# Short attentions: row maxima subtracted by VectorE on the way from PSUM to SBUF

## The diff under test

VectorE, after the maximum of a slot, adds the negated maxima to the scores itself, reading PSUM and writing SBUF (`probs`). ScalarE takes the exponential in place in `probs`. The stage "shift" is gone from TensorE, with its two matmuls for each slot and its second identity matrix where no distance bias needs one.

```diff
-        nmax = [sb(f"nmax{s}", [P, H], F32R) for s in per]
+        nmax = [sb(f"nmax{s}", [P, H]) for s in per]
...
                 def exponentials(i, g):
                     for s in slots_of(g):
                         act.wait_ge(shifted, count(i, s))
-                        nc.scalar.activation(probs[s][:].rearrange("p (r h) k -> p r (h k)", r=2), ps[s][:, :, 0:RC],
-                                             ACT.Exp).then_inc(probs_ready, 1)
+                        nc.scalar.activation(probs[s][:], probs[s][:], ACT.Exp).then_inc(probs_ready, 1)
...
                         dve.wait_ge(scores_in_psum, count(i, s))
                         nc.vector.tensor_reduce(nmax[s][:].rearrange("p (r h) -> p r h", r=2), scores, AX.X, ALU.max, negate=True).then_inc(max_ready, 1)
+                        dve.wait_ge(max_ready, count(i, s))
+                        nc.vector.tensor_tensor(probs[s][:].rearrange("p (r h) k -> p r h k", r=2), scores,
+                                                nmax[s][:].rearrange("p (r h) -> p r h", r=2).unsqueeze(3).broadcast_to([P, 2, HR, L]),
+                                                ALU.add).then_inc(shifted, 1)
...
-                def subtract_max(i, g):
-                    for s in slots_of(g):
-                        pe.wait_ge(max_ready, count(i, s))
-                        for r in range(2):
-                            m = nc.tensor.matmul(ps[s][:, r, 0:RC], ident_r[:],
-                                                 nmax[s][:, r * HR:(r + 1) * HR].unsqueeze(2).broadcast_to([P, HR, L]),
-                                                 start=False, stop=True, skip_group_check=True)
-                        m.then_inc(shifted, 1)
...
                 in_order({"turn": turn, "latent": project_latent, "turn_latent": turn_latent, "project": project, "scores": scores,
-                          "shift": subtract_max, "turn_probs": turn_probs, "weigh": weigh, "turn_att": turn_att, "out": output})
+                          "turn_probs": turn_probs, "weigh": weigh, "turn_att": turn_att, "out": output})
```

More of the change, by code:

```diff
@@ L85, in attention_phase @@
         ident_b = None if alibi else sb("ident_b", [P, P], BF16)
-        ident_r = sb("ident_r", [P, P], F32R)
+        ident_r = sb("ident_r", [P, P], F32R) if alibi else None
         mask = None if alibi else sb("mask", [P, RC], BF16)
@@ L364, in _ @@
                 act.wait_ge(weights_loaded, 16 * len(loads))
-                nc.scalar.activation(ident_r[:], ident[:], ACT.Copy).then_inc(ident_r_ready, 1)
-                if not alibi:
+                if alibi:
+                    nc.scalar.activation(ident_r[:], ident[:], ACT.Copy).then_inc(ident_r_ready, 1)
+                else:
                     nc.scalar.activation(ident_b[:], ident[:], ACT.Copy).then_inc(ident_b_ready, 1)
@@ L608, in scores @@
                     if i == 0 and g == 0:
-                        pe.wait_ge(ident_r_ready, 1)
                         if alibi:
+                            pe.wait_ge(ident_r_ready, 1)
                             pe.wait_ge(alibi_split, 1)
```

## The program it belongs to

```python
scores = jnp.einsum('bhqd,bhkd->bhqk', q, k) * SCALE
causal = jnp.arange(sq)[:, None] >= jnp.arange(sk)[None, :]
scores = jnp.where(causal[None, None], scores, NEG)
attn = jax.nn.softmax(scores, axis=-1)      # exp(scores - max) / sum
out = jnp.einsum('bhqk,bhkd->bhqd', attn, v)
return out.transpose(0, 2, 1, 3).reshape(b, sq, d) @ Wo.T
```

## Where the time went without the edit

| what | value |
|---|---|
| median of 3 runs | 1827.23 us (1820.3 to 1831.83) |
| profiled execution, its own time | 1832.03 us |
| its span | 1830.3 us |
| mean granted TensorE clock | 0.94 of full speed |
| busy: TensorE, VectorE, ScalarE, GpSimd | 1605.0, 1179.2, 966.6, 611.3 us |
| from 0 to 120 us (xattn0): TensorE, VectorE busy | 97.26, 61.33 us |
| from 236 to 350 us (ffn0a): TensorE, VectorE busy | 79.36, 63.24 us |
| from 1408 to 1546 us (attn1): TensorE, VectorE busy | 113.25, 81.48 us |
| from 1546 to 1690 us (ffn1a): TensorE, VectorE busy | 114.30, 95.11 us |

### Profiler output for the unedited kernel

One profiled execution on the slowest core, in us unless ns is written; L12 is line 12 of the kernel. 1 busy time (PEld: TensorE's weight loads), 2 busy tenths in 40 slices (PEclk: granted clock), 3 DMA queues, 4 the chain that ended last, 5 costly groups with the idle time before them and its releaser, 6 DMA issues. The chain is left out here.

```text
span 1830.3 us, 48623 instructions
## 1 busy us (share of the span) xinstructions
PE 1605.0 (88%) x17399; PEld 1239.7 (68%) x17414; DVE 1179.2 (64%) x2787; ACT 966.6 (53%) x1860; POOL 611.3 (33%) x613
## 2 busy tenths in 40 slices
PE   7967548699679999999999999999996896887898
PEld 4643235467447888888888888888885564565667
DVE  4643837356466687777778777877872664675444
ACT  3534124343147677777777777777774332343342
POOL 3311035311274344334434443443340432432000
PEclk9976779899889999999999999999998998899899
DMA  1110011200324445454545454554542001000110
GB/s 43 30 47 12 11 34 37 90 18 22 91 72 98 122 118 127 121 123 125 131 125 122 122 127 118 130 129 120 126 104 51 12 22 40 15 27 28 66 30 18
DMA packets 101949, 137.52 MB, mean 75 GB/s; under 512 B 27480, under 2 KB 71769, under 8 KB 101342
## 3 DMA queue, kind: packets, MB, share of 16 engines
q1 hardware_dynamic: 101854, 136.22, 29.1%
HBM read 46.97 MB, written 10.49 MB: 31 GB/s over the span
## 5 line engine op out<-in xcount | busy, mean ns | idle before, releaser
L1843 DVE TENSOR_REDUCE xattn_part_max<-xattn_ring 128x1 f32<-128x400 f32 (+1 forms) x1024 | 523.2, 567 | 161.7 <-PE xattn_ring L1964 158.8
L1754 ACT ACTIVATE xattn_expo<-xattn_ps_b 128x512 f32<-128x512 f32 (+1 forms) x832 | 455.2, 599 | 167.7 <-PE xattn_ps_b L1987 126.5
L1964 PE MATMUL xattn_ring<-xattn_k_hi,xattn_q_bd_r 128*128 128x400 f32 (+1 forms) x1024 | 335.7, 384 | 10.1 <-DVE xattn_part_max L1843 8.2
L1987 PE MATMUL xattn_ps_b<-xattn_q_block,xattn_k_block 104*128 104x256 f32 (+1 forms) x1664 | 338.7, 300 | 6.4 <-DMA xattn_k_block<-xattn_k_lo 4.0
L1987 PEld LDWEIGHTS xattn_ps_b<-xattn_q_block,xattn_k_block 104*128 104x128 f32 (+1 forms) x1664 | 280.0, 187 | 36.4 <-issue 11.1
L1661 POOL TENSOR_TENSOR xattn_k_lo<-xattn_k_full,xattn_k_hi 128x400 fp32r<-128x400 f32 (+1 forms) x128 | 138.8, 1084 | 480.8 <-ACT xattn_k_full L1726 476.0
L1964 PEld LDWEIGHTS xattn_ring<-xattn_k_hi,xattn_q_bd_r 128*128 128x128 f32 x1024 | 177.0, 191 | 48.4 <-issue 24.1
L2002 PE MATMUL xattn_ps_o<-xattn_expo,xattn_v 128*32 128x128 f32 x6656 | 209.3, 275 | 0.1
L2002 PEld LDWEIGHTS xattn_ps_o<-xattn_expo,xattn_v 128*32 128x32 f32 x6656 | 174.4, 110 | 45.3 <-ACT xattn_expo L1754 26.7
L1952 PE MATMUL xattn_ring<-xattn_w_kv,xattn_c 128*128 128x128 f32 (+1 forms) x832 | 115.9, 278 | 0.0
L1948 PE MATMUL xattn_ring<-xattn_c,xattn_w_kv 128*128 128x400 f32 (+1 forms) x256 | 109.3, 508 | 1.3 <-DMA xattn_c<-ctxT 1.3
(11 more groups left out here) (415 smaller groups left out, 2624.2 us busy)
## 6 DMA issues: line engine op xcount, KB each, us to landing
xattn_k_block<-xattn_k_hi SPq DMA_DIRECT2D x256, 100.1 KB, 2.2
xattn_c<-ctxT SPq DMA_DIRECT2D x32, 800.5 KB, 4.0
xattn_k_block<-xattn_k_hi SPq DMA_DIRECT2D x256, 100.0 KB, 2.2
xattn_k_block<-xattn_k_lo SPq DMA_DIRECT2D x128, 100.1 KB, 2.2
xattn_k_block<-xattn_k_lo SPq DMA_DIRECT2D x128, 100.0 KB, 2.2
ffn0m_w<-moe_w SPq DMA_DIRECT2D x2, 1024.0 KB, 6.1
ffn1m_w<-moe_w SPq DMA_DIRECT2D x2, 1024.0 KB, 6.1
xattn_x<-x SPq DMA_DIRECT2D x16, 64.0 KB, 2.0
```

The lines of the kernel that those rows point to most:

```text
L1754: nc.scalar.activation(expo[n % EXPOS][0:kn, half * 512:half * 512 + 512], ps_b[0:kn, h % SCORES], ACT.Exp).then_inc(exp_ready, 1)
L1843: nc.vector.tensor_reduce(part_max[:, j, c:c + 1], src[:, 0:CK[c][1]], AX.X, ALU.max).then_inc(first_max, 1)
L1964: nc.tensor.matmul(dst[:, 0:w], q_bd_r[par][:, j * Q:(j + 1) * Q], k_hi[:, a:a + w], start=True, stop=True).then_inc(first_in_psum, 1)
L1987: m = nc.tensor.matmul(ps_b[0:kn, h % SCORES, blk % 2 * BC:(blk % 2 + 1) * BC], k_block[par][:, blk, k0:k0 + kn], q_block[par][:, blk * BC ...
```

## Timing with the edit

Run time went up by 4.4%.

The changed kernel took 1906.26 us (median of 4 runs, 1904.7 to 1909.65) against 1827.18 us before (median of 4): a ratio of 1.0438, 95% interval 1.0402 to 1.0475, some 79 us slower. The profiled execution has a span of 1907.9 us.

The account below looks back on a forecast made before the run. It took a cycle through all engines to bound the four short attentions, not the busiest engine. About 43 us for seven halves of each phase plus perhaps 3 us for first scores led to 1872 us, range 1850 to 1892.

Parts of the forecast that it names:

- The direction and the mechanism: Four short attentions: a cycle through all engines binds them, VectorE's added pass lengthens it; slower by over 1%, chance 0.90.
- 1.7, 0.95, 1.1 and 2.1: Microseconds that stay of VectorE's added pass per half of xattn0, ffn0a, attn1 and ffn1a, after its idle time hides some.
- the 0.1 us: Each half: estimated cost of the added waits between maximum and subtraction, raising 5.9 us to some 6.2 over four phases.
- Its rival: Four phases: TensorE sets the pace, its 41 us of shift matmuls come off in part, near 1800 us; over 1% faster: 0.03.
- the rest of each half stays as it is: Each half of the four phases: it grows only by VectorE's unhidden pass and added waits, some 6.2 us over one half each.
- The sum: Four phases: seven halves of each, about 43 us together, plus perhaps 3 us for the first scores.
- a longer idle TensorE may lose clock: TensorE: longer idle time may lose granted clock, which would add to the time; no size given.
- The removed matmuls: TensorE, two identity matmuls a slot: they stood largely inside VectorE's own time; about 41 us busy over four phases.
- The first scores of each attention: Start of each of the four phases: the added pass there, hidden in part, adds perhaps 3 us in all.
- ScalarE's way: ScalarE's exponentials: a shorter way, worth less than a microsecond together with the missing second identity.
- the turning of the probabilities: After the exponentials: these come later, but the turning waits behind the projection anyway; no cost given.

## Review

### Why the prediction was wrong

The main cause of the 79 us has two parts. VectorE's added pass over the scores lies on the cycle of each half (in a half of one of the four short attentions, xattn0, ffn0a, attn1 and ffn1a, one group of two tiles goes from its projection to its scores, and the group behind to the closing sum that ends its tiles) and brings most of some 50 us: with the pass in place and TensorE kept busy by matmuls that nobody reads, the kernel took 1877.16 us against 1824.4 us before. The other 29 us are TensorE's clock: without that filling the changed kernel took 1906.26 us, ratio 1.0438 against 1.0279. These 29 us are the least that the clock cost, as with the filling the granted clock was still 0.97 of full speed in two of the four attentions.

1. **The direction and the mechanism held.** The prediction said that the phases are bound by a cycle through the engines in which VectorE goes from the two maxima to the closing sum, and that the removed shift matmuls stand inside VectorE's time. From the first maximum to the next projection a half grew by 1.62 us in xattn0, 0.86 in ffn0a, 1.03 in attn1 and 2.10 in ffn1a, where it gave 1.7, 0.95, 1.1 and 2.1; the 0.1 us that it added to each for waits between maximum and subtraction did not show. Its rival, in which TensorE sets the pace and the removed matmuls come off the span, is out: without shift and without pass the kernel took 1817.23 us, only 7 us less than before, though 41 us of matmuls were gone. In that run ffn1a lost 6.7 us to the clock; the other three attentions gained 8.9 us in their cycles, of 30 us of matmuls removed.

2. **The step that failed is that the rest of each half stays as it is.** The sum took some 43 us of VectorE (seven halves of 6.2 us, over four attentions) and 3 us for the first scores, and held everything else equal; that a longer idle TensorE may lose clock stood there as one sentence, without a price, and the range ended at 1892 us. In xattn0 the stretch from a projection to the next first maximum, with the same matmuls, went from 8.56 to 11.39 us, at a granted clock of 0.73 in place of 1.00, after TensorE had been idle for 2.98 us. So this half lost more to the clock (2.83 us) than to the pass (1.62 us). With TensorE filled the same stretch took 8.58 us. The sum had no term for this: the change makes one idle time of the former waits and the former shift matmuls, and the first projection behind it then took 0.77 us in place of 0.46.

3. **The removed matmuls were counted as worth little, which is true only while nothing else changes.** Without the pass, removing them gave 0.4%. Beside the pass, it cost 1.1%: with the pass put in and the shift left on TensorE the kernel took 1883.89 us, and the change, which removes the shift too, 1906.26 us. They stood in the middle of TensorE's idle time and kept most of its clock: in xattn0 the granted clock was 0.96 with the pass and the shift, and 0.82 with the pass and no shift.

4. **The first scores of each attention** were set at 3 us for all four. This term was too small: the stretch from the last closing sum of attn1 to the first of ffn1a, in which no other stage runs and the first scores of ffn1a lie, went from 47.2 us to 50.2, 51.0 and 51.2 us in the three kernels with the pass, so that one of the four alone took 3 to 4 us. For the other three it stays open, as their first scores share a stretch with stages that are not touched or with the start of the kernel.

5. **ScalarE's way** was called shorter, which is wrong: the exponential of 1024 columns took 1057 ns in place from SBUF, 1023 ns from PSUM before. In xattn0 the turning of the probabilities follows the projections without a wait for the exponential, so nothing shows that it cost time.

The Trainium skill ("TensorE: Matmul & The Clock Gate", section "HAM oscillation — how this bites in real kernels") describes a loop in which each pass waits, so that TensorE falls back to the lower clock each time and starts the next pass slow. The trace agrees on the loop, with shorter waits than the 3 to 5 us of that example: in xattn0 an idle time of 2.35 to 2.98 us stands before five projections in a row, and the granted clock behind each falls to 0.50, as from 71.89 to 76.30 us.

### What to carry to other kernels

Work taken from TensorE in a kernel that another engine paces is worth only the waits that it ends (8.9 us of 30 in the cycles of three attentions here), and it may be what keeps TensorE's clock up. When a change puts work on a slower engine of a cycle, add up the one idle time that TensorE gets from it, and price the matmuls behind it at half speed as well; here the clock was at least 29 of 79 us. A quick test is to fill that idle time with matmuls that nobody reads: if the kernel gets faster and the granted clock rises, the clock was a part of the loss.

### What the runs showed of the hardware that was not expected

The clock also fell behind idle times below 2 us, and behind the same idle time it did not always fall. In ffn0a of the changed kernel two halves in succession, with 1.89 and 1.90 us of idle time before the projection (in brackets):

```profile
325.34 0.46 PE L599 MATMUL ffn0a_ps<-ffn0a_hT,ffn0a_w_in 128*128 128x128 f32 x2 [1.89 <-DVE ffn0a_yb L546]
...
325.63 0.39 PE L600 MATMUL ffn0a_ps<-ffn0a_hT,ffn0a_w_in 128*128 128x128 f32 x2
...
337.33 0.57 PE L599 MATMUL ffn0a_ps<-ffn0a_hT,ffn0a_w_in 128*128 128x128 f32 x2 [1.90 <-DVE ffn0a_yb L546]
...
337.69 0.64 PE L600 MATMUL ffn0a_ps<-ffn0a_hT,ffn0a_w_in 128*128 128x128 f32 x2
```

The first half ran on at full speed, the second fell. Without shift and without pass, ffn1a fell to 0.92 with a longest idle time of some 1.48 us, before the turning of the latent. In the kernel before, no idle time of TensorE in the four stretches from the first to the last closing sum was longer than 0.77 us, and its clock there was 1.00. So the clock of a phase comes out between the levels (0.82, 0.90, 0.92 and 0.84 in the changed kernel) as a mean over time at either: in xattn0 it fell behind each of five idle times in a row, in ffn0a behind three of five.
